# Attention probabilities of a fused Flamingo block: split in row layout and turned by one transposing DMA per query tile

## What was changed

The scaled probabilities are split before they are turned. ACT writes the high part in float16 from the exponentials (`pn[:, s % 4, 0, :]`), with the reciprocal of the row sum and the factor 2^14 in one scale; DVE writes the low part from the same operands. A transposing DMA of 128 x 1024 float16 (256 KB) then turns both parts of a tile from SBUF to SBUF. The PE transposes, the normalising pass in place and the reads of `ps_t` go; DVE gets one more small instruction per tile, `row_scale`. The two PSUM banks of the transposes go to G and V; the pieces of the sums run skip, skip, attention, attention in place of skip, attention, skip, attention; SP's loads and stores are spread over the slots, with the turns between them. In the last batch the weight loads stand between two turns in the queue.

```diff
-            pth = sb("pth", [P, 2, MT, CH], F16)
-            ptl = sb("ptl", [P, 2, MT, CH], F16)
+            pn = sb("pn", [P, 4, 2, M], F16)
+            pt = sb("pt", [P, 2, 2 * MT, CH], F16)
+            rrec = sb("rrec", [P, 4], F32)
...
-            ps_gv = [ps_s[0], ps_a[0], ps_s[1], ps_a[1]]
+            ps_gv = [ps_g[0], ps_g[1], ps_g[0], ps_g[1]]
...
+                    def turn_p(b, s, first):
+                        j = TPB * b + s
+                        q = s // TPC
+                        sp.wait_ge(s_pnl, j + 1)
+                        if not (first and q < 2):
+                            sp.wait_ge(s_att, XPB * b + CT * q - 2)
+                        sp.dma_start_transpose(
+                            out=pt[:, q % 2, :, (s % TPC) * P:(s % TPC + 1) * P],
+                            in_=pn[:, s % 4, :, :].rearrange("p h m -> p (h m)")).then_inc(s_pt[s % 4], 16)
...
+                        for s in range(TPB):
+                            if s >= 2:
+                                turn_p(b, s - 2, first)
+                            elif not first:
+                                turn_p(b - 1, TPB - 2 + s, False)
...
+                            if s in LOADS:
+                                q = LOADS[s]
+                                if last:
+                                    if q == 0:
+                                        load_ffn_weights()
+                                else:
+                                    if not first:
+                                        sp.wait_ge(s_x1_stored[q], 16 * CT * b)
+                                    load_x(b + 1, 1 - par, q)
...
+                    LOADS = {1: 0, 2: 1, 5: 2, 9: 3}
...
-                            act.wait_ge(s_t, j - 3)
+                            act.wait_ge(s_pnl, j - 3)
...
-                    def p_high(j, s):
-                        act.wait_ge(s_t, j + 1)
-                        nc.scalar.activation(pth[:, (s // TPC) % 2, :, (s % TPC) * P:(s % TPC + 1) * P],
-                                             ps_t[s % 2][:, :].rearrange("p (t n) -> p t n", t=MT),
-                                             ACT.Copy, scale=2.0 ** P_EXP).then_inc(s_pth, 1)
-
-                    def p_normalise(j, s):
-                        act.wait_ge(s_rinv, j + 1)
-                        nc.scalar.activation(pf[:, s % 4, :], pf[:, s % 4, :], ACT.Copy,
-                                             scale=rinv[:, s % 4:s % 4 + 1]).then_inc(s_pn, 1)
+                    def p_high(b, s, first):
+                        act.wait_ge(s_rinv, TPB * b + s + 1)
+                        if not (first and s < 4):
+                            act.wait_ge(s_pt[s % 4], 16 * (4 * b + s // 4))
+                        nc.scalar.activation(pn[:, s % 4, 0, :], pf[:, s % 4, :], ACT.Copy,
+                                             scale=rinv[:, s % 4:s % 4 + 1]).then_inc(s_pnh, 1)
...
+                    def row_scale(j, s):
+                        dve.wait_ge(s_rrec, j + 1)
+                        nc.vector.tensor_scalar(rinv[:, s % 4:s % 4 + 1], rrec[:, s % 4:s % 4 + 1], 2.0 ** P_EXP, None,
+                                                ALU.mult).then_inc(s_rinv, 1)
+
+                    def p_low(b, s, first):
+                        dve.wait_ge(s_pnh, TPB * b + s + 1)
+                        nc.vector.scalar_tensor_tensor(out=pn[:, s % 4, 1, :], in0=pf[:, s % 4, :],
+                                                       scalar=rinv[:, s % 4:s % 4 + 1], in1=pn[:, s % 4, 0, :],
+                                                       op0=ALU.mult, op1=ALU.subtract).then_inc(s_pnl, 1)
...
-                    def transpose_p(j, s):
-                        pe.wait_ge(s_pn, j + 1)
-                        if not (isinstance(j, int) and j < 2):
-                            pe.wait_ge(s_ptl, j - 1)
-                        for mt in range(MT):
-                            ins = nc.tensor.transpose(ps_t[s % 2][:, mt * P:(mt + 1) * P],
-                                                      pf[:, s % 4, mt * P:(mt + 1) * P], ident[:, :])
-                        ins.then_inc(s_t, 1)
...
-                            pe.wait_ge(s_ptl, TPB * b + TPC * (q + 1))
+                            for i in range(TPC):
+                                pe.wait_ge(s_pt[i], 16 * (4 * b + q + 1))
...
-                                        (pth[:, q % 2, m, :], ptl[:, q % 2, m, :])) for m in range(MT)], s_att)
+                                        (pt[:, q % 2, m, :], pt[:, q % 2, MT + m, :])) for m in range(MT)], s_att)
```

More of the change, by code:

```diff
@@ L173, in flamingo_kernel @@
             ps_e = [ps("ps_e0"), ps("ps_e1")]
-            ps_t = [ps("ps_t0"), ps("ps_t1")]
+            ps_g = [ps("ps_g0"), ps("ps_g1")]
             ps_s = [ps("ps_s0"), ps("ps_s1")]
             ps_a = [ps("ps_a0"), ps("ps_a1")]
-            ps_gv = [ps_s[0], ps_a[0], ps_s[1], ps_a[1]]
-            ps_wt = [ps_t[0], ps_t[1], ps_e[1]]
+            ps_gv = [ps_g[0], ps_g[1], ps_g[0], ps_g[1]]
+            ps_wt = [ps_g[0], ps_g[1], ps_e[1]]
             s_w_in = [sem("s_wqk_in"), sem("s_wvskip_in")]
@@ L218, in flamingo_kernel @@
             s_rinv = sem("s_rinv")
[L219 to L222, removed]
+            s_rrec = sem("s_rrec")
+            s_pnh = sem("s_pnh")
+            s_pnl = sem("s_pnl")
+            s_pt = [sem(f"s_pt{i}") for i in range(4)]
             s_skip = sem("s_skip")
@@ L246, in piece @@
                 q, rest = divmod(s - LAG if s >= LAG else s - LAG + TPB, 2 * CT)
-                return (b, par, q, rest // 2, rest % 2) if s >= LAG else (b - 1, 1 - par, q, rest // 2, rest % 2)
+                return (b, par, q, rest % 2, rest // 2) if s >= LAG else (b - 1, 1 - par, q, rest % 2, rest // 2)
             GV = {9: 0, 10: 1, 11: 2, 12: 3}
@@ L300, in load_ffn_weights @@
                                      ).then_inc(s_bias_in, 16)
-                    def emit(b, par, first, last):
[L303 to L324, removed]
+                    def turn_p(b, s, first):
[7 more added lines that the diff above has]
+                            in_=pn[:, s % 4, :, :].rearrange("p h m -> p (h m)")).then_inc(s_pt[s % 4], 16)
@@ new lines, in store_quarter @@
+                    def store_quarter(b, par, q):
+                        for ct in range(CT):
+                            store_x1(b, par, q, ct, XPB * b + CT * q + ct)
+                    def emit(b, par, first, last):
+                        for s in range(TPB):
[3 more added lines that the diff above has]
+                                turn_p(b - 1, TPB - 2 + s, False)
+                            if s == 0:
+                                if not last:
+                                    sp.wait_ge(s_ctxl, b + 1)
+                                    sp.dma_start(ctxr[:, :, :], ctx_rows[b + 1, :, :, :]).then_inc(s_ctx_in, 16)
+                            if not first:
+                                if s == 0:
+                                    store_quarter(b - 1, 1 - par, 1)
+                                if s == 4:
+                                    store_quarter(b - 1, 1 - par, 2)
+                                if s == 8:
+                                    store_quarter(b - 1, 1 - par, 3)
+                            if s in LOADS:
[4 more added lines that the diff above has]
+                                else:
+                                    if not first:
+                                        sp.wait_ge(s_x1_stored[q], 16 * CT * b)
+                                    load_x(b + 1, 1 - par, q)
+                            if s == 12:
+                                store_quarter(b, par, 0)
@@ L325, in _ @@
+                    LOADS = {1: 0, 2: 1, 5: 2, 9: 3}
+                    for b in range(B):
+                        emit(b, b % 2, b == 0, b == B - 1)
+                    for s in (TPB - 2, TPB - 1):
+                        turn_p(B - 1, s, False)
+                    for q in (1, 2, 3):
+                        store_quarter(B - 1, (B - 1) % 2, q)
                     for q in range(NQ):
@@ L454, in emit @@
                             exp_tile(b, par, s, first)
[L455 to L458, removed]
+                            if s >= 1:
+                                p_high(b, s - 1, first)
+                            elif not first:
+                                p_high(b - 1, TPB - 1, False)
                             if s == 2:
@@ L473, in _ @@
                     batches(emit, act)
-                    p_normalise(TPB * B - 1, TPB - 1)
-                    for s in (TPB - 2, TPB - 1):
-                        p_high(TPB * (B - 1) + s, s)
+                    p_high(B - 1, TPB - 1, False)
                 @block.vector
@@ L555, in row_max, with row_bias @@
                     def row_max(b, par, s):
-                        j = TPB * b + s
-                        dve.wait_ge(s_energy, j + 1)
+                        dve.wait_ge(s_energy, TPB * b + s + 1)
```

(35 more changed lines are left out.)

## The computation

```python
# x: [16, 256, 2048], ctx: [16, 256, 512], all float32
def attention(u, ctx):                    # u = layernorm(x, axis=-1)
    q = einsum('oc,bcn->bon', Wq, u)
    k = einsum('oc,bcm->bom', Wk, ctx)
    v = einsum('oc,bcm->bom', Wv, ctx)
    energy = einsum('bcn,bcm->bnm', q, k) / sqrt(256)
    p = softmax(energy, axis=-1)          # [16, 2048, 512]
    return einsum('oc,bcn->bon', Wskip, u) + einsum('bnm,bcm->bcn', p, v)
x = x + tanh(g_xattn) * attention(layernorm(x), ctx)
x = x + tanh(g_ffn) * ffn(layernorm(x))   # [*, 2048] @ [2048, 2048], LoRA folded in, plus bias
```

## Where the time went without the edit

| | before |
|---|---|
| time, median of 3 runs | 2514.16 us (2513.28 to 2516.32) |
| the profiled execution: span | 2513.7 us |
| the profiled execution: mean granted TensorE clock | 0.995 |
| PE busy | 2458.3 us (98%) |
| DVE busy | 1273.9 us (51%) |
| ACT busy | 784.3 us (31%) |
| from 500 to 1000 us (attention): PE, DVE, ACT busy | 489.84, 392.53, 316.63 us of 500 |
| from 500 to 1000 us: share of the DMA engines, rate | 0.26, 87 GB/s |
| first matmuls of the second stage's weights | at about 1095 us |

### Its profile

One profiled execution on the slowest core, in us unless ns is written; L12 is line 12 of the kernel. 1 busy time (PEld: TensorE's weight loads), 2 busy tenths in 40 slices (PEclk: granted clock), 3 DMA queues, 4 the chain that ended last, 5 costly groups with the idle time before them and its releaser, 6 DMA issues.

```text
span 2513.7 us, 33062 instructions
## 1 busy us (share of the span) xinstructions
PE 2458.3 (98%) x12000; PEld 1207.0 (48%) x12000; DVE 1273.9 (51%) x2475; ACT 784.3 (31%) x1493; POOL 335.9 (13%) x250
## 2 busy tenths in 40 slices
PE   5999999999999999999999999999999999999999
PEld 2555555555555555555444444444444444444444
DVE  6777777777777777756232323232323232323230
ACT  4666666666666666634000000000000000000000
POOL 1111111111111111201010101010101010101010
PEclk8999999999999999999999999999999999999999
DMA  3222222222222222545222222121313131313120
GB/s 117 80 93 93 92 80 83 88 92 85 82 80 88 92 88 92 143 158 171 65 88 63 91 60 93 57 95 55 97 53 99 51 100 50 100 50 100 52 65 34
DMA packets 105982, 214.87 MB, mean 85 GB/s; under 512 B 30512, under 2 KB 31536, under 8 KB 97584
## 3 DMA queue, kind: packets, MB, share of 16 engines
q1 hardware_dynamic: 101296, 197.19, 24.0%
q10 hardware_dynamic: 4608, 16.78, 2.2%
HBM read 113.25 MB, written 67.11 MB: 72 GB/s over the span
## 4 chain that ended last, share of the span: by engine, by line
PE 55%; SPq 0%; DVE 0%; DMA 0%; ACT 0%; issue 0%; POOL 0%
PE ps_f L1146 18%; PE ps_f L1144 18%; PE ps_f L1145 18%; PE ps_w L1123 2%; PE ps_w L1120 1%; SPq L933 0%; DVE stats L1019 0%; DVE wl L1069 0%; DMA u<-u2t 0%; DVE u L1037 0%; DVE u2t L1049 0%; DVE xring L1063 0%; DVE u2t L1054 0%; ACT wh L991 0%; ACT u2t L998 0%
## 5 line engine op out<-in xcount | busy, mean ns | idle before, releaser
L1144 PE MATMUL ps_f<-wh,u2t 128*128 128x512 f16 x2048 | 776.8, 379 | 2.7 <-DVE u2t L1054 2.7
L1146 PE MATMUL ps_f<-wh,u2t 128*128 128x512 f16 x2048 | 777.0, 379 | 0.0
L1145 PE MATMUL ps_f<-wl,u2t 128*128 128x512 f16 x2048 | 776.9, 379 | 0.0
L998 ACT ACTIVATE u2t<-u 128x512 f16<-128x512 f32 x128 | 70.3, 618 | 1200.2 <-DMA u<-u2t 1200.2
L1063 DVE SCALAR_TENSOR_TENSOR xring<-ps_f,a_ffn,xring 128x512 f32<-128x512 f32 x128 | 96.1, 751 | 669.7 <-PE ps_f L1146 669.1
L1144 PEld LDWEIGHTS ps_f<-wh,u2t 128*128 128x128 f16 x2048 | 200.6, 98 | 245.4 <-issue 4.3
L1145 PEld LDWEIGHTS ps_f<-wl,u2t 128*128 128x128 f16 x2048 | 200.6, 98 | 242.0 <-issue 0.8
L1146 PEld LDWEIGHTS ps_f<-wh,u2t 128*128 128x128 f16 x2048 | 200.5, 98 | 242.0 <-issue 0.6
L419 ACT ACTIVATE pf<-ps_e,nbias,e_scale 128x512 f32<-128x512 f32 x256 | 199.1, 778 | 290.2 <-DVE nbias L563 288.1
L1054 DVE TENSOR_TENSOR u2t<-u,u2t 128x512 f16<-128x512 f32 x128 | 82.5, 686 | 257.3 <-ACT u2t L998 257.3
L558 DVE TENSOR_REDUCE nmax<-ps_e 128x1 f32<-128x512 f32 x256 | 175.3, 685 | 63.4 <-PE ps_e L731 58.6
(11 more groups left out here) (137 smaller groups left out, 2645.1 us busy)
## 6 DMA issues: line engine op xcount, KB each, us to landing
xb<-in_x SPq DMA_DIRECT2D x64, 512.0 KB, 4.7
x_scratch<-xb SPq DMA_DIRECT2D x128, 256.0 KB, 2.5
xring<-x_scratch SPq DMA_DIRECT2D x32, 1024.0 KB, 5.3
u<-u2t SPq DMA_DIRECT2D x512, 64.0 KB, 2.0
out<-xring SPq DMA_DIRECT2D x31, 1024.0 KB, 3.9
wscan<-in_L_ffn_W ACTq DMA_DIRECT2D x32, 512.0 KB, 4.4
xring<-in_L_ffn_W SPq DMA_DIRECT2D x12, 1024.0 KB, 5.0
ctxr<-in_ctx SPq DMA_DIRECT2D x16, 512.0 KB, 4.3
```

The source lines that it names most:

```text
L1144: nc.tensor.matmul(ps_f[oc][:, :], hi, wh[:, n, :], start=kt == 0, stop=False)
L1145: nc.tensor.matmul(ps_f[oc][:, :], hi, wl[:, n, :], start=False, stop=False)
L1146: ins = nc.tensor.matmul(ps_f[oc][:, :], lo, wh[:, n, :], start=False, stop=kt == KT - 1)
```

## Forecast, written ahead of the run

The prediction took PE to bound the attention stage, busy 489.84 of 500 us. It summed 2514.2 - 112.6 + 10 + 15 = 2427 us and forecast 2428 us, range 2398 to 2600 us.

## On the chip

The kernel needs nearly the same time, 0.35% more.

The kernel takes 2525.18 us after the change (median of 7 runs, 2517.66 to 2527.88) against 2515.56 us before it in the same comparison (7 runs): a ratio of 1.0035, 95% interval 1.0025 to 1.0044. It became slower by a third of a per cent, where 87 us less was forecast.

A forecast was written before the change was run, and what follows sets the result against it.

The forecast's parts named there:

- a slow transposing DMA: Attention stage, strongest way to the other side: over 4.13 us a tile in the queue; at 5 us, about 2740 us.
- PE time that is taken out comes off the end, until something else runs out.: Attention stage: PE is busy 489.84 of 500 us with short waits, so removed PE time shortens the kernel.
- VectorE at 88 to 92%: Attention stage: VectorE's busy share of the new slot of about 3.69 us per tile, with `row_scale` adding about 0.15 us.
- The 10 us for energies that wait for late exponentials: Attention stage: 10 us added because VectorE fills most of the new slot and slots are uneven.
- the same as before: Attention stage: VectorE's low part of the probabilities was to cost what it cost before the change.
- The transposing DMA, to be hidden at an ordinary speed: Attention stage: a turn at about 3.3 us, even at twice that latency, is hidden; its part is wanted about 7 us later.
- about 15 us, once: Last batch: turns queue behind adapter, weight and bias loads landing 3.9 to 13.1 us after issue; about 15 us beyond the slack.
- The second stage stays as it is.: Second stage, behind the attention stage: no change in its time, so no term in the sum.
- -112.6: Attention stage: ceiling of the gain, four transposes per query tile, 0.44 us each tile over 256 tiles, 112.6 us.

## Afterwards

### Why the prediction was wrong

The forecast was 2428 us and faster; measured were 2525.18 us and slower, ratio 1.0035. Its range held the time by luck: it reached to 2600 us for the sake of a slow transposing DMA, which did not come. The direction and nearly all of the saving were missed.

**The main cause.** Once PE has less to do, it waits for GpSimd in every batch. GpSimd makes the next context's maximum over the partitions (an all-reduce) and only behind it `ul`, the low part of the normalised x, for the third quarter of the queries, which the energies of the ninth of the 16 tiles need (slot 8). That is one chain of 17.8 us from its input on, of which 0.38 us is the all-reduce and 2.3 us the low part; nearly all the rest are two stops, before and behind the all-reduce. PE now waits 4.1 us for its end (median), where it waited 0.6 before, and behind nearly every such wait it runs at half clock for 3.4 or 6.8 us. Of the 7.04 us that the transposes took in a batch, 1.27 came off: 65.84 us before, 64.57 after. With the all-reduce left out, the kernel after took 2476.27 us in place of 2525.18, and its batch 61.34 us: 3.2 of the missing microseconds came back, and no wait for `ul` was left. What still keeps the batch from 57.0 us, PE's own work, is late exponentials (below). Outside the ordinary batches 15.6 us were lost in the last batch and 15.9 us in the second stage.

**"PE time that is taken out comes off the end, until something else runs out."** This step failed. The second half of the sentence was true, but only busy times were searched for what might run out: VectorE at 88 to 92% was named, GpSimd at 13% busy wasn't looked at. Its chain has hardly any busy time, so no share shows it. The page of before had the hint, a small one:

```profile
L731 PE MATMUL ps_e<-gh,uh 128*128 128x512 f16 x512 | 195.2, 381 | 11.2 <-POOL ul L345 11.2
```

All 11.2 us of PE's idle time ahead of energies ended with GpSimd's `ul`, once in 14 of the 16 batches. A releaser that ends a wait in nearly every batch, be it of half a microsecond, is a path with no slack left: what is taken from PE ahead of that point comes back as waiting. With the all-reduce left out of the kernel before, it took 2488.82 us (ratio 0.9889) and PE had no idle time in the stretch from 500 to 940 us: the chain was a limit before the change too, for 1.8 us of a batch.

**The 10 us for energies that wait for late exponentials, with VectorE at 88 to 92% of a slot.** The mechanism was right and the size was not. Without the all-reduce a batch took 61.34 us, 4.3 above the floor of 57.0 (PE's 64.01 us of work in a batch before, less 7.04). Halving VectorE's low part on top of that took it to 59.46. So over 16 batches 30 us (16 x 1.9) are shown to be VectorE's, of some 70 (16 x 4.3) that lie behind the first limit, where 10 were set down. PE's waits there all end with exponentials, but what holds those of the other 40 us no run shows. Two things were missed. The low part was taken to cost "the same as before", 671 ns; it takes 857 ns. Where it runs free it takes 742, since it now reads both operands from SBUF, and 32 times, twice a batch, it takes 1.66 us: all 32 began while GpSimd was writing `ul`, and none of the short ones did (at 90.66 to 92.32 us, for instance, with `ul` from 90.61 to 91.78). The Trainium skill, "SBUF — State Buffer", section "SBUF: two separate sides", says that VectorE operations with two SBUF inputs and GpSimd operations that read SBUF take one shared port pair exclusively. The trace agrees: before the change, with one operand in PSUM, 32 of the 256 low parts began while `ul` was being written too, and none took more than 692 ns. The small instruction behind each row maximum, `nbias`, for which the exponential waits, also has two inputs in SBUF: in 47 of the 49 cases in which it began while GpSimd was writing `ul` it took 0.74 us or more in place of 0.16, and before the change in 46 of 48. That VectorE, 90% busy with uneven slots, passes such a delay on to the next slots is likely, and no run separates it.

**The transposing DMA, to be hidden at an ordinary speed.** Right for an ordinary batch. It lands in 3.1 us, and PE's waits there end with `ul` and the exponentials, not with a turn. What it added came by an indirect way: cut to an eighth, the turns gave back 1.8 us a batch, and GpSimd got from its input to the all-reduce in 6.5 us where it took 7.9 with whole turns.

**The last batch, where the loads in front of the turns were to cost about 15 us, once.** Right in place and size, in part by luck: the prediction counted the 3.9 to 13.1 us until such loads land, and beyond that SP needs 19 us merely to issue them. It does so from 1010 to 1029 us, the next turn is issued at 1029.4 and lands 12.3 us later, at 1041.7. The waits of the kernel after, 1000 to 1050 us:

```profile
ACT pn L455 <- DMA pt<-pn: 21.5, 1, 21.5
...
PE ps_e L761 <- ACT pf L447: 16.4, 1, 16.4
```

ACT waits 21.5 us for a buffer of `pn` that isn't turned yet, and PE 16.4 us for ACT. The last batch took 86.6 us for 78.0, with 7 us less to do: 15.6 us lost. With turns of an eighth it still took 86.0 us. The trace shows the wait; no run moved the loads.

**"The second stage stays as it is."** This failed too, by 15.9 us, a term that the sum had at nothing, and it alone turns no difference into a loss. The diff takes instructions out of the first stage, so the second stage's code lies elsewhere. PE's loop there then fetched code in every iteration (75 transfers in all for 32) and stopped for 1.9 to 2.4 us at each of the five jumps back, with 3.4 us at half clock behind three of them. With 38 do-nothing instructions put ahead, which give the loop its old place within a block of 256, there were 30 transfers, the products took 1331.6 us in place of 1347.1, and the kernel took 2513.83 us, ratio 0.9991 (0.9981 to 1.0000) against before the change. So without this accident the change makes no difference that matters: the attention stage as a whole gained next to nothing. The Trainium skill, "Runtime: NRT & Kernel Launch", section "Instruction fetch mechanics", has blocks of 16 KiB or 256 instructions, and a stop where a taken branch leads to a block that isn't there. The trace agrees with both: the 30 transfers moved 0.49 MB, 16 KB each, and the stops are at the jump. Between 1503 and 1670 us, about one iteration, there is 1 transfer before the change and 9 after it, so before it the loop was held whole. Why a start 38 instructions earlier undoes that no run here shows.

**The sum.** Forecast: -112.6 + 10 + 15 = -87.6 us. In the profiled executions, against that -112.6: about 69 us were lost in batches 4 to 15 (12 x 5.77), 24 in what lies ahead of them (3.8 us longer, with 20 us of transposes taken out), 15.6 in the last batch and 15.9 in the products, and 0.9 gained in the weights. These 124 us less the 112 taken out are the 12 us between the spans, 2526.1 and 2513.7.

### What to carry to other kernels

Before work is taken from the engine that is busy throughout, follow each small wait in front of it to its releaser, and ask how long that chain is from its start and how much of it shrinks with the change. A GpSimd engine at 13% busy can set the pace, because the stops around its all-reduce aren't busy time; to put such an all-reduce behind what PE needs next, and not in front of it, is the order to try (no run here tried it). When a stage changes time though the diff doesn't touch it, compare the transfers of instructions in the two profiles: a loop can begin to miss its code from its place alone, and a shift by some do-nothing instructions tests it in one run. And when a reduction of work moves operands from PSUM to SBUF, look at what GpSimd does in the same moments.

### What the runs showed of the hardware

- A transposing DMA of 128 x 1024 float16 from SBUF to SBUF lands in 3.1 us (median of 124), and takes SP 1.23 to 1.29 us to issue where nothing stands in its way (up to 5.7 us behind the loads of the last batch); in the windows of this kernel the DMA share rose from 0.26 to 0.67 with one every 4 us. Turning an eighth of it lands in 2.2 us.
- A GpSimd all-reduce of one column took 0.38 us, and 5.9 to 8.0 us of standstill before it and 6.9 to 7.7 us behind it in the batches shown.
- PE's granted clock went to its lower level (1.2 GHz) around 14 of the 15 waits of 2.3 to 4.9 us for `ul` in the kernel after, and behind three of the five stops of 1.86 to 2.39 us at the loop's jumps; after a stop of 2.11 us the matmuls came 0.43 us apart for about 3.5 us.
- A VectorE instruction with two inputs in SBUF and 512 columns took 742 ns, and 1.66 us in all 32 cases in which it began while GpSimd was writing `ul`.
- With a loop of 1,558 PE instructions the products took 1331.6 us without a stop, or 1347.1 us with one at each of five jumps back, by a shift of 38 instructions.
